# When the weights of a later stage are converted to bf16 in DRAM: from chunk 28 of the dequantization instead of chunk 12

### What is the reference?

```python
x = x + 0.5 * ffn(layernorm(x))      # first call
x = x + mixer(layernorm(x))          # W_in, causal convolution, chunked scan, W_out
x = x + 0.5 * ffn(layernorm(x))      # second call, same weights

def ffn(h):                          # D = 1024, three blocks of two linears
    for blk in range(3):
        y = gelu(layernorm(qlora_linear(h, 2 * blk)))
        h = qlora_linear(y, 2 * blk + 1) + h
    return h
def qlora_linear(x, i):              # q: int32 in 0..15; scale: one per 16 inputs
    w = (q[i] / 7.5 - 1) * repeat(scale[i], 16)
    return x @ w.T + bias[i] + (x @ la[i].T) @ lb[i].T
```

### What does the change do?

GpSimd's copies of `winp` start at chunk 28 and not 13, one to a chunk up to chunk 37, then two to a chunk, and the last five behind the last chunk. Its copies of `cdg` start at chunk 30 and not 12. Nothing else moves: the other edits let preparatory steps share semaphores (`prep` in place of `spl`, `bsp` and `lab`; `nwp` for `nbs`; `bmean` for `bc`; `mprep` is dropped), with the same waits in the same places.

```diff
     def pool_ffn(e, call):
         if call == 0:
             for k in range(48):
                 w, dc = k // 8, k % 8
                 e.wait_ge(s["wb"], k + 1)
                 e.dma_start(out=wdq[w, dc * 128:(dc + 1) * 128, :],
                             in_=wtile(0, w, dc)).then_inc(s["wdqst%d" % (w % 4)], 16)
 
-                if k >= 13:
-                    e.dma_start(out=winb[k - 13], in_=winp[k - 13]).then_inc(s["winc"], 16)
-                if 12 <= k < 30:
-                    e.dma_start(out=cdgb[k - 12], in_=cdg[k - 12]).then_inc(s["winc"], 16)
+                if k >= 28:
+                    for i in ((k - 28,) if k < 38 else (2 * k - 66, 2 * k - 65)):
+                        e.dma_start(out=winb[i], in_=winp[i]).then_inc(s["winc"], 16)
+                if k >= 30:
+                    e.dma_start(out=cdgb[k - 30], in_=cdg[k - 30]).then_inc(s["winc"], 16)
+            for i in range(30, 35):
+                e.dma_start(out=winb[i], in_=winp[i]).then_inc(s["winc"], 16)
```

The semaphores, by the example of `bsp`:

```diff
-        e.tensor_copy(out=bsp_sb[:, 0:48], in_=bc_sb[:]).then_inc(s["bsp"], 1)
-        e.wait_ge(s["bsp"], 1)
+        e.tensor_copy(out=bsp_sb[:, 0:48], in_=bc_sb[:]).then_inc(s["prep"], 1)
+        e.wait_ge(s["prep"], 6)
```

More of the change, by code:

```diff
@@ L22 @@
 NMCONST = 16 * 8
-SEMS = ("c_small", "c_la", "c_lb", "lab", "bsp", "bmm", "bmean", "bc", "sst", "scs", "spl", "sc0", "sc1", "sc2", "sc3", "laa", "c_sm2", "q0",
+SEMS = ("c_small", "c_la", "c_lb", "prep", "bmm", "bmean", "sst", "scs", "sc0", "sc1", "sc2", "sc3", "laa", "c_sm2", "q0",
         "q1", "q2", "q3", "lomm", "tA", "nm", "wb", "wdqst0", "wdqst1", "wdqst2",
@@ L29 @@
         "xst2", "l1mm", "l2mm", "yev", "ysq", "ystat", "yln", "yr", "ynm", "g", "res",
-        "mconst", "mprep", "alx", "winc", "wi0", "wi1", "wi2", "wi3", "wi4", "wo0",
+        "mconst", "alx", "winc", "wi0", "wi1", "wi2", "wi3", "wi4", "wo0",
         "wo1", "xo0", "xo1", "xo2", "ost0", "ost1", "ost2", "projmm", "evac", "halo", "csil",
@@ L35 @@
         "yg", "ysqz", "gsum", "gsq", "gm2", "gvar", "gln", "grr", "omm", "oadd", "mrows", "mset", "x2", "xsa", "xsb", "xlast", "xlst", "nwp",
-        "nbs", "wof0", "wof1", "wof2", "wof3", "wocc", "wosc", "womm", "wocen", "wost0", "wost1", "oscl",
+        "wof0", "wof1", "wof2", "wof3", "wocc", "wosc", "womm", "wocen", "wost0", "wost1", "oscl",
         "asp0", "asp1", "cvmm", "xbs", "cdl0", "cdl1", "cdl2", "wo2", "wo3", "wo4")
@@ L408, in pe_deq @@
             if k == 0:
-                e.wait_ge(s["spl"], 5)
+                e.wait_ge(s["prep"], 5)
             else:
@@ L416, in pe_deq @@
         if k == 0:
-            e.wait_ge(s["lab"], 3)
+            e.wait_ge(s["prep"], 12)
             e.wait_ge(s["laa"], 1)
@@ L442, in pe_wout @@
         if och == 0:
-            e.wait_ge(s["nwp"], 2)
+            e.wait_ge(s["nwp"], 3)
             e.wait_ge(s["wb"], 48)
@@ L507, in pe_ffn @@
             e.wait_ge(s["c_small"], 16 * 4)
-            e.wait_ge(s["bsp"], 4)
+            e.wait_ge(s["prep"], 9)
             for i in range(3):
@@ L836, in dve_split @@
         e.tensor_scalar(out=sstage, in0=sstage, scalar1=1.0 / 7.5, scalar2=None,
[L837 to L840, removed]
+                        op0=OP.mult).then_inc(s["prep"], 1)
+        e.wait_ge(s["prep"], 1)
+        e.tensor_copy(out=spl, in_=sstage).then_inc(s["prep"], 1)
+        e.wait_ge(s["prep"], 2)
         e.tensor_tensor(out=sstage[64:128, :], in0=sstage[64:128, :], in1=spl[64:128, :],
[L842 to L845, removed]
+                        op=OP.subtract).then_inc(s["prep"], 1)
+        e.wait_ge(s["prep"], 3)
+        e.tensor_copy(out=spl[64:128, :], in_=sstage[64:128, :]).then_inc(s["prep"], 1)
+        e.wait_ge(s["prep"], 4)
         e.tensor_tensor(out=spl[96:128, :], in0=sstage[96:128, :], in1=spl[96:128, :],
-                        op=OP.subtract).then_inc(s["spl"], 1)
+                        op=OP.subtract).then_inc(s["prep"], 1)
     def dve_deq(e, k):
@@ L900, in dve_wprep @@
         nb2 = nb2_sb[:].rearrange("p (j r) -> p j r", r=2)
-        e.tensor_copy(out=nb2[:, :, 0], in_=nbc_sb[:]).then_inc(s["nbs"], 1)
-        e.wait_ge(s["nbs"], 1)
+        e.tensor_copy(out=nb2[:, :, 0], in_=nbc_sb[:]).then_inc(s["nwp"], 1)
+        e.wait_ge(s["nwp"], 2)
         e.tensor_tensor(out=nb2[:, :, 1], in0=nbc_sb[:], in1=nb2[:, :, 0],
@@ L971, in dve_mprep @@
         e.tensor_scalar(out=nega[:, 1:2], in0=nega[:, 0:1], scalar1=-1.0, scalar2=None,
-                        op0=OP.mult).then_inc(s["mprep"], 1)
+                        op0=OP.mult)
     def dve_prep(e):
@@ L976, in dve_prep @@
         e.wait_ge(s["c_small"], 16 * 4)
-        e.tensor_copy(out=bsp_sb[:, 0:48], in_=bc_sb[:]).then_inc(s["bsp"], 1)
-        e.wait_ge(s["bsp"], 1)
+        e.tensor_copy(out=bsp_sb[:, 0:48], in_=bc_sb[:]).then_inc(s["prep"], 1)
+        e.wait_ge(s["prep"], 6)
         e.tensor_tensor(out=mu_sb[:, 0:48], in0=bc_sb[:], in1=bsp_sb[:, 0:48],
[L981 to L984, removed]
+                        op=OP.subtract).then_inc(s["prep"], 1)
+        e.wait_ge(s["prep"], 7)
+        e.tensor_copy(out=bsp_sb[:, 48:96], in_=mu_sb[:, 0:48]).then_inc(s["prep"], 1)
+        e.wait_ge(s["prep"], 8)
         e.tensor_tensor(out=bsp_sb[:, 96:144], in0=mu_sb[:, 0:48], in1=bsp_sb[:, 48:96],
-                        op=OP.subtract).then_inc(s["bsp"], 1)
+                        op=OP.subtract).then_inc(s["prep"], 1)
         e.wait_ge(s["c_lb"], 32)
@@ L992, in dve_prep @@
                         scalar2=None, op0=OP.mult, op1=OP.add,
-                        accum_out=lbs[0:64, 1:2]).then_inc(s["lab"], 1)
-        e.wait_ge(s["lab"], 1)
+                        accum_out=lbs[0:64, 1:2]).then_inc(s["prep"], 1)
+        e.wait_ge(s["prep"], 10)
         e.tensor_tensor(out=lbs[:, 2:3], in0=lbs[:, 0:1], in1=evm_sb[:], op=OP.mult)
         e.tensor_tensor(out=lbs[0:64, 3:4], in0=lbs[0:64, 1:2], in1=evm_sb[0:64, :],
-                        op=OP.mult).then_inc(s["lab"], 1)
-        e.wait_ge(s["lab"], 2)
+                        op=OP.mult).then_inc(s["prep"], 1)
+        e.wait_ge(s["prep"], 11)
         e.tensor_scalar(out=lb_sb[:, 0:D], in0=lb_f[:, 0:D], scalar1=lbs[:, 2:3], scalar2=None,
@@ L1001, in dve_prep @@
         e.tensor_scalar(out=lb_sb[0:64, D:2 * D], in0=lb_f[0:64, D:2 * D],
-                        scalar1=lbs[0:64, 3:4], scalar2=None, op0=OP.add).then_inc(s["lab"], 1)
+                        scalar1=lbs[0:64, 3:4], scalar2=None, op0=OP.add).then_inc(s["prep"], 1)
     def dve_bias(e):
@@ L1013, in dve_bias @@
                                 scalar1=bnm[:, i:i + 1], scalar2=None, op0=OP.add)
-        b.then_inc(s["bc"], 1)
-        e.wait_ge(s["bc"], 1)
+        b.then_inc(s["bmean"], 1)
+        e.wait_ge(s["bmean"], 4)
     def dve_ffn(e, call):
```

### What does the profiler show before the change?

One profiled execution on the slowest core, in us unless ns is written; L12 is line 12 of the kernel. 1 busy time (PEld: TensorE's weight loads), 2 busy tenths in 40 slices (PEclk: granted clock), 3 DMA queues, 4 the chain that ended last, 5 costly groups with the idle time before them and its releaser, 6 DMA issues.

```text
span 1603.0 us, 25163 instructions; the slowest of 8 cores (1579.1 to 1603.0 us)
## 1 busy us (share of the span) xinstructions
PE 1433.1 (89%) x7379; PEld 641.1 (40%) x7379; DVE 949.6 (59%) x1241; ACT 798.4 (50%) x1153; POOL 424.7 (26%) x563
## 2 busy tenths in 40 slices
PE   2388898899888888799999999999889999999997
PEld 0033343344344433344444444444434444444443
DVE  6576665566677736757735783676566543433455
ACT  2145443344456375567526752674353654454552
POOL 0010121111132144825842583246243000000000
PEclk9599999899999998899999999999999999999999
DMA  8977698588865354332463345235705101300045
GB/s 232 268 246 184 156 212 195 149 203 206 246 224 177 100 176 141 95 96 77 128 206 100 90 138 193 90 108 156 232 24 194 69 1 53 132 0 1 1 160 181
DMA packets 95225, 226.09 MB, mean 141 GB/s; under 512 B 12740, under 2 KB 22376, under 8 KB 92872
## 3 DMA queue, kind: packets, MB, share of 16 engines
q1 hardware_dynamic: 79016, 169.17, 35.0%
q0 software_dynamic: 14336, 52.21, 12.2%
q10 hardware_dynamic: 1744, 3.11, 0.7%
HBM read 192.31 MB, written 55.18 MB: 154 GB/s over the span
## 4 chain that ended last, share of the span: by engine, by line
PE 70%; DMA 11%; DVE 7%; issue 6%; ACT 4%; POOL 1%; SPq 1%; DVEq 0%; ACTq 0%; POOLq 0%
PE ps L483 32%; PE ps L556 14%; PE ps L708 7%; DMA scb<-scd 6%; PE ps L567 3%; PE ps L436 2%; PE ps L678 2%; DMA qi<-wqt 2%; PE ps L392 1%; PE ps L398 1%; PE ps L629 1%; PE ps L630 1%; DMA wbuf<-sct 1%; DMA wi<-winb 1%; PE ps L694 1%
## 5 line engine op out<-in xcount | busy, mean ns | idle before, releaser
L483 PE MATMUL ps<-hb,wbuf 128*128 128x512 bf16 x1536 | 353.0, 388 | 26.5 <-DVE hb L822 12.6
L483 PE MATMUL ps<-ybuf,wbuf 128*128 128x512 bf16 x1536 | 347.5, 383 | 25.9 <-DVE wbuf L888 19.6
L556 PE MATMUL ps<-hb,wi 128*128 128x512 bf16 x1120 | 266.6, 386 | 11.2 <-DMA wi<-winb 5.4
L483 PEld LDWEIGHTS ps<-hb,wbuf 128*128 128x128 bf16 x1536 | 149.5, 99 | 222.5 <-issue 56.9
L483 PEld LDWEIGHTS ps<-ybuf,wbuf 128*128 128x128 bf16 x1536 | 150.6, 99 | 214.7 <-issue 42.6
L1345 ACT ACTIVATE ybuf<-ps,bc_sb 128x512 bf16<-128x512 f32 x192 | 128.9, 683 | 168.8 <-PE ps L483 168.8
L938 DVE SCALAR_TENSOR_TENSOR hb<-ps,bc_sb,hb 128x512 bf16<-128x512 f32 x192 | 141.2, 748 | 118.9 <-PE ps L483 118.7
L556 PEld LDWEIGHTS ps<-hb,wi 128*128 128x128 bf16 x1120 | 109.5, 99 | 147.0 <-issue 25.4
L923 DVE TENSOR_TENSOR sqb<-ybuf 128x2048 bf16<-128x2048 bf16 x48 | 57.7, 1222 | 139.7 <-ACT ybuf L1345 139.7
L1362 ACT ACTIVATE ybuf<-ybuf,lnb_sb,lnw_sb 128x512 bf16<-128x512 bf16 x192 | 138.5, 801 | 0.3
L1636 POOL DMA_DIRECT2D wdq<-wbuf x48 | 27.5, 574 | 368.5 <-DVE wbuf L883 202.5
(11 more groups left out here) (179 smaller groups left out, 1986.9 us busy)
## 6 DMA issues: line engine op xcount, KB each, us to landing
wi<-winb SPq DMA_DIRECT2D x140, 256.0 KB, 3.1
qi<-wqt SPq DMA_DIRECT2D x48, 512.0 KB, 17.9
scb<-scd SPq DMA_DIRECT2D x40, 512.0 KB
xh<-xin SPq DMA_DIRECT2D x16, 1024.0 KB, 15.9
wo<-woutb SPq DMA_DIRECT2D x64, 256.0 KB, 3.7
wdq<-wbuf POOLq DMA_DIRECT2D x48, 256.0 KB, 8.2
wbuf<-wdq SPq DMA_DIRECT2D x48, 256.0 KB, 5.4
out<-xh POOLq DMA_DIRECT2D x10, 1024.0 KB, 6.6
```

The lines of the kernel that those rows point to most:

```text
L483: mm = e.matmul(out=bank(G % 3), lhsT=wtile(call, w, dc)[:, och * 128:och * 128 + 128], rhs=hchunk(dc, t) if which == 1 else ychunk(n, dc) ...
L556: mm = e.matmul(out=ubank(u), lhsT=wslot(u)[:, dc * 128:(dc + 1) * 128], rhs=hchunk(dc, t), start=dc == 0, stop=dc == 7)
```

### What were the times without the change?

| | us |
|---|---|
| median of 3 runs (lowest, highest) | 1599.08 (1598.82, 1601.32) |
| profiled execution, slowest core (core 1) | 1603.0 |
| cores 0 to 7 of it | 1594.1, 1603.0, 1587.9, 1579.1, 1589.4, 1581.7, 1583.3, 1590.4 |
| TensorE busy, core 1 | 1433.1 (89%) |
| VectorE busy, core 1 | 949.6 (59%) |
| VectorE waiting for the scales' load (`scb`), 90 to 430 us: core 0, 3, 7 | 24.1, 0.2, 5.7 |

### What did the forecast say?

Between 113 and 425 us, chunks with late scales hold up VectorE and with it TensorE. Core 1 gains 15 us and pays 9, core 7 pays 6, so the slowest core ends some 6 us lower: 1593 us, between 1581 and 1612.

### Faster or slower?

Slower: a run takes 1.8% more time than it did.

| | us |
|---|---|
| before, median of 4 runs (lowest, highest) | 1598.95 (1595.14, 1601.32) |
| after, median of 4 runs (lowest, highest) | 1627.62 (1626.33, 1629.08) |
| ratio, 95% interval | 1.018 (1.0146 to 1.0214) |
| profiled execution after, slowest core (core 7) | 1625.8 |
| cores 0 to 7 of it | 1609.9, 1622.7, 1620.0, 1611.8, 1604.8, 1619.3, 1624.0, 1625.8 |

The kernel became slower by 1.8%. In some executions the cores of one die show a lower granted clock and take longer; every time and ratio in this document is of the executions without that. In the profiled executions all eight cores of after lie above the slowest core of before, 1604.8 against 1603.0.

A forecast was written before the change was run, and what follows sets the result against it.

The forecast's parts named there:

- The stall before chunk 31 goes, worth 15 us on core 1.: Weight chunks 24 to 31: with copies taken out before chunk 28, their loads are no longer behind; core 1 regains about 15 us.
- The 4.5 MB added to chunks 32 to 47 mostly fit, for about 9 us.: Chunks 32 to 47: added copies mostly fit; about 6 us for the last four chunks, some 3 us before.
- Core 7 pays some 6 us, so the slowest core ends lower.: Core 7, at 1590.4 us against 1603.0, gains little and pays 6 us; the slowest core ends some 6 us lower.
- The conversions behind the last chunk fall in a stretch with room.: After the last weight chunk: the five conversions left fall where there is room; no cost given.
- The way to the other side: Traffic leaves the stretch before 240 us; the last three chunk groups each wait like chunk 31: about 1612 us; slower 0.34.

### Why was the prediction wrong?

The change moved 53 conversions fp32 to bf16 from the stretch of 113 to 425 us to one of 264 to 450 us, so that most of them fall among weight chunks 32 to 47. It was expected to end at 1593 us, 6 us faster; it took 1627.6, 29 slower.

**The main cause** is the DMA time of conversions whose source is fp32, put among weight chunks 32 to 47, where four chunks a phase need 4 MB loaded and VectorE takes them in order. On core 1 GpSimd's queue went from 28.1% to 45.2% of the 16 DMA engines between 290 and 430 us, SyncE's loads fell from 19.05 to 16.12 MB, and VectorE waited 44.9 us for scales where it had waited 24.3. With the same copies in the same places reading bf16 data (patterns in place of the mixer's weights), the kernel took 1603.2 us instead of 1627.6, the queue's share was 30.1%, and TensorE had no gap from 290 to 400 us. With no copy among the chunks at all, VectorE waited 1.5 us at most for scales and chunk 47 started at 395 to 405 us, against 417 to 442 in the changed kernel. Moving the large copies alone gave 1611.0 us, the small ones alone 1613.6: each half costs its share.

Point by point:

- *The stall before chunk 31 goes, worth 15 us on core 1.* Right, and a little less. The wait of 12.41 us vanished and chunk 31 started 13.3 us earlier.
- *The 4.5 MB added to chunks 32 to 47 mostly fit, for about 9 us.* This is the step that failed. It counted the conversions by the bytes they write: 3 MB of them were to fit but for some 3 us, and the last 1.5 MB, at the 256 GB/s of the busiest stretch, to cost 6. At that rate all 4.5 MB would be 18 us of DMA time. But where nothing else ran, behind the chunks in the kernel with all 53 there, conversions alone kept all 16 engines full at 110 GB/s written, 9.1 us a MB, and among the other traffic they took an estimated 6 to 7 us a MB, so the 4.7 MB (10 times 0.262 and 16 times 0.131) come to about 30 us or more. In the trace the queue took 23.9 us more on core 1 and 28.8 us more on core 7 (26.0% to 46.6% of 140 us), where the DMA engines had been idle for 31 and 27 us in all of that stretch (shares of 0.72 and 0.98 on core 1, of 0.80 and 0.84 on core 7). That left little room on core 1 and none on core 7, and in the last stretch, from 400 to 430 us on core 1, the rate fell from 256 to 214 GB/s where it had been taken for fixed. Between chunks 31 and 47 core 1 lost 35.5 us, four times the 9.
- *Core 7 pays some 6 us, so the slowest core ends lower.* Wrong with the step before it: core 7's waits for scales rose from 5.7 to 48.8 us and it became the slowest. Cores that hadn't stalled before (3, 5 and 6, at 1579.1 to 1583.3 us) went to 1611.8, 1619.3 and 1624.0.
- *The conversions behind the last chunk fall in a stretch with room.* Not borne out as a rule. The changed kernel's five cost little: from chunk 47 to the mixer it takes 131.7 us on core 1, 133.4 before, and in the mean of the cores 134.5 against 132.5, most of it on core 0 (143.1 against 130.3). But with 15 there and no doubling the kernel took 1629.4 us, and with all 53 there 1659.9, though core 1's share from 430 to 560 us had been 0.52. The stretch has idle DMA time and no slack: the stores of x stood behind the copies in one queue, so that the loads behind them waited for 31 to 35 us at a stretch on seven cores with 15 copies there, and for 79 to 83 us with 53.
- *The way to the other side*, by which moving traffic out of a stretch without waits for DMA into a fuller one makes each of the last three groups of four chunks wait, was told rightly. On core 1 the last chunks of these groups wait 5.67, 9.63 and 20.13 us. From 120 to 240 us TensorE was busy 108.57 us before and after. It was priced at 1612 us, and the end lay 16 us above that.

The Trainium skill, page "DMA: Bandwidth & Descriptors", section "Queues, rings and completion order", says that each DMA engine goes round between the queues that have work for it, a packet at a time. The shares agree with it: GpSimd's queue took its 17.1% of the time partly from SyncE's, which fell from 49.4% to 43.2% although its loads were the ones waited for. That the turns go by packets no run here shows.

Two things stay open. The bf16 copies differ from the conversions in two ways, half the bytes read and no change of type, and these runs don't part the two, nor tell whether the time goes in the DMA engines or in memory. By an estimate the copies of 290 to 430 us on core 1 cost 3.5 us a MB written from bf16 and 7 from fp32, with stores at 2.8 taken off, which goes with the halved source but doesn't prove it. And why halving the cost won back about 70% of the loss in the mean of the cores, and nearly all on the slowest, isn't shown; that waits grow steeply once a share nears 1 would explain it.

### What carries over to other kernels?

Background copies are priced by the share of DMA time that their queue takes in a stretch where they already run, not by the bytes that a conversion writes at the best rate seen for other traffic. Then that time goes against the idle DMA time of the stretch they are moved into, and against which loads there are waited for at once: the stretch to fill is the one whose loads land long before their use, and here it was the one that the change emptied. A copy issued ahead of a store on the same queue also delays that store, so a mean share of 0.5 doesn't show that there is room. Where the slowest of eight cores is the metric, the mean of the cores is worth a look too: with the bf16 copies the one stood 4 us above the kernel before and the other 9.

### What did the runs show of the hardware?

- A copy from DRAM to DRAM that reads bf16 and writes bf16 is far cheaper than one of as many elements that reads fp32: with stores among them, 3.28 against 5.51 us of all 16 DMA engines for each counted MB on core 1, 3.23 to 3.49 against 5.27 to 5.78 over the cores.
- Conversions fp32 to bf16 from DRAM to DRAM, alone on the DMA engines of a core, wrote 110 GB/s at a share of 100.3% (core 3, with all 53 copies behind the last chunk): 9.1 us of all 16 engines a MB. Stores of bf16 chunks took 2.8.
- An issue on SyncE's queue isn't always short: in the kernel with 15 copies behind the last chunk two loads of 1 MB took 45.30 us to issue on core 1 and 0.82 to 1.50 us on the other cores. In the changed kernel the same two took 28.12 us on core 0. What sets this isn't shown.
- A store waits behind the copies issued ahead of it on the same queue: a store of x kept SyncE waiting for at most 6.2 us before, for 31 to 35 us on seven cores with 15 copies ahead of it, and for 79 to 83 us with 53.
- The cores don't lose alike, nor is it the same cores each time: before, cores 0 and 1 waited 24 us for scales and core 3 waited 0.2, and in the changed kernel's four executions the slowest core was core 7, 4, 1 and 4.
